# Graph attention with residual and layer norm: the key order of 32x32 block transposes, and the transfers that spread them over the partitions

**Profile.** How to read it: one execution, slowest core, us unless ns; L and a number is a source line. 1 busy time by engine, 2 the same in 40 slices (tenths; PEclk the granted TensorE clock), 3 DMA queues, 4 the chain that set the end, 5 groups by cost and what they waited for, 6 DMA issues and landing times.

```text
span 588.9 us, 15282 instructions
## 1 busy us (share of the span) xinstructions
PE 581.1 (99%) x4843; PEld 535.4 (91%) x4843; DVE 463.3 (79%) x1605; ACT 424.5 (72%) x1263; POOL 474.2 (81%) x421
## 2 busy tenths in 40 slices
PE   8999999999999999999999999999999999999996
PEld 8999999999999999999999999999999999999975
DVE  5769777788777797777797777887777987777976
ACT  5887786677786677776677866777866777766782
POOL 0889888888788987888878888887889878888773
PEclk9999999999999999999999999999999999999999
DMA  8256466666565665556665555665666756565672
GB/s 265 69 134 165 109 167 159 160 178 145 148 159 159 159 179 138 154 158 159 165 153 152 158 158 158 177 146 148 160 158 160 182 135 154 153 167 140 165 185 82
DMA packets 69976, 91.56 MB, mean 155 GB/s; under 512 B 10305, under 2 KB 65857, under 8 KB 69953
## 3 DMA queue, kind: packets, MB, share of 16 engines
q1 hardware_dynamic: 69952, 91.27, 58.9%
HBM read 29.89 MB, written 12.58 MB: 72 GB/s over the span
## 4 chain that ended last, share of the span: by engine, by line
PE 97%; DVE 1%; DMA 1%; issue 0%; SPq 0%; POOLq 0%; POOL 0%; ACT 0%; DVEq 0%
PE bank_s L294 53%; PE bank_c L294 16%; PE bank_c L355 14%; PE bank_s L338 13%; DMA wk_raw<-wk_dram 1%; PE bank_s L434 0%; PE bank_c L441 0%; PE bank_s L441 0%; DVE probs L639 0%; DVE ctx_lo L651 0%; POOLq L39 0%; DVE stats L675 0%; DVE wk_lo L623 0%; DVE y L670 0%; POOL rstd L831 0%
## 5 line engine op out<-in xcount | busy, mean ns | idle before, releaser
L824 POOL TENSOR_TENSOR probs<-probs,inv 128x512 f32<-128x512 f32 x192 | 198.2, 1042 | 88.8 <-DVE inv L646 85.8
L639 DVE CUSTOM_DVE_ANT_0 probs<-bank_s,mask 128x256 f32<-128x256 f32 x384 | 141.3, 418 | 97.4 <-PE bank_s L338 97.4
L495 ACT ACTIVATE probs<-probs,least 128x256 f32<-128x256 f32 x384 | 190.7, 515 | 1.4 <-DVE least L639 1.3
L837 POOL TENSOR_TENSOR qk_lo<-qk,qk_hi 128x512 fp32r<-128x512 f32 x93 | 123.2, 1350 | 1.7 <-ACT qk_hi L521 1.7
L659 DVE STREAM_TRANSPOSE blocks<-probs 128x512 f32<-128x512 f32 x186 | 124.5, 692 | 0.0
L512 ACT ACTIVATE qk<-bank_s,bcol 128x256 f32<-128x256 f32 x96 | 45.7, 476 | 104.0 <-PE bank_s L294 104.0
L355 PE MATMUL bank_c<-probsT,v 128*64 128x256 f32 x720 | 84.3, 383 | 0.0
L294 PE MATMUL bank_s<-xT_hi,wk_hi 128*128 128x256 f32 x288 | 80.5, 279 | 0.3 <-DVE wk_lo L623 0.3
L294 PE MATMUL bank_s<-xT_lo,wk_hi 128*128 128x256 f32 x288 | 80.5, 280 | 0.0
L294 PE MATMUL bank_s<-xT_hi,wk_lo 128*128 128x256 f32 x288 | 80.4, 279 | 0.0
L294 PE MATMUL bank_s<-xT_lo,wq_hi 128*128 128x256 f32 x288 | 80.3, 280 | 0.0
(11 more groups left out here) (88 smaller groups left out, 1443.4 us busy)
## 6 DMA issues: line engine op xcount, KB each, us to landing
probsT<-blocks SPq DMA_DIRECT2D x480, 96.0 KB, 2.1
xT_raw<-xT_dram SPq DMA_DIRECT2D x32, 384.0 KB, 3.2
resid<-x_dram SPq DMA_DIRECT2D x32, 384.0 KB, 4.7
out_dram<-y SPq DMA_DIRECT2D x31, 384.0 KB, 5.1
adj_in<-adj_dram SPq DMA_DIRECT2D x32, 64.0 KB, 2.8
blocks<-blocks SPq DMA_DIRECT2D x16, 96.0 KB, 2.1
wq_raw<-wq_dram SPq DMA_DIRECT2D x3, 192.0 KB, 4.6
wk_raw<-wk_dram SPq DMA_DIRECT2D x3, 192.0 KB, 4.7
```

What stands on the lines that cost most here:

```text
L495: e = act.activation(probs[:, h, j, :], probs[:, h, j, :], ACT.Exp, bias=least[:, h, j:j + 1], scale=-1.0, accum_out=total[:, h, j:j + 1])
L639: m = dve.tensor_tensor_reduce(probs[:, h, j, :], score_bank(h, par)[:, j * T:(j + 1) * T], mask[par][:, j, :], -SCALE, LEAST_START, ALU.a ...
L824: pool.tensor_tensor(probs[:, h], probs[:, h], inv[:, h, :].unsqueeze(2).to_broadcast((P, J, T)), ALU.mult).then_inc(probs_done[h], 1)
L837: pool.tensor_tensor(qk_lo[:, c], qk[:, c], qk_hi[:, c].bitcast(F32), ALU.subtract).then_inc(qk_done[c], 1)
```

**Timings so far.**

| what | value |
|---|---|
| time, median of three runs | 590.78 us |
| the profiled execution: time, span | 591.12 us, 588.9 us |
| TensorE matmul busy | 581.1 us, 99% of the span |
| VectorE busy | 463.3 us, 79% |
| ScalarE busy | 424.5 us, 72% |
| GpSimd busy | 474.2 us, 81% |
| one steady slot (chain pieces at 302.72 and 320.59 us) | 17.87 us |
| mean granted TensorE clock | 0.998 of full speed |
| landing of one 96 KB move, of one 384 KB load of xT, from issue | 2.1 us, 3.2 us |

**Task.**

```python
q, k, v = heads(x @ Wq + bq), heads(x @ Wk + bk), heads(x @ Wv + bv)
scores = einsum('bhqd,bhkd->bhqk', q, k) / sqrt(64)
probs = softmax(scores + where(adj, 0.0, -9e15), axis=-1)
ctx = einsum('bhqk,bhkd->bhqd', probs, v)      # needs probs with keys on the partitions
x = layernorm(x + (ctx @ Wf + bf))
```

**Change tried.** The key that a transpose block takes as its row a, for quadrant r, is now 4a + r of each 128 keys, where it was 32r + a. A transpose therefore reads every fourth key, and block r of partition a belongs on partition 4a + r. One transfer then takes the 32 partitions of source quadrant i, with their four blocks each, to all 128 partitions. The layout of `blocks` puts the quadrant outside the key half, so that a source partition is contiguous; `moved_late` views the same memory in the old order of dimensions. The semaphore counts follow the number of transfers.

```diff
-        blocks = pair("blocks", [P, J, QUADS, HEADS, J, BLOCK])
+        blocks = pair("blocks", [P, QUADS, J, HEADS, J, BLOCK])
...
-        moved_late = blocks[1]
+        moved_late = blocks[1][:].rearrange("p r k h j b -> p (r k h j b)").rearrange(
+            "p (k i h j b) -> p k i h j b", k=J, i=QUADS, h=HEADS, j=J)
...
-            return n * (8 * QUADS * QUADS) + 8 * QUADS * QUADS * (2 - par)
+            return n * (8 * QUADS) + 8 * QUADS * (2 - par)
...
                 for i in range(QUADS):
-                    for r in range(QUADS):
-                        sp.dma_start(to[r * BLOCK:(r + 1) * BLOCK, :, i].rearrange("p k h j b -> p k (h j b)"),
-                                     blocks[par][i * BLOCK:(i + 1) * BLOCK, :, r].rearrange("p k h j b -> p k (h j b)")
-                                     ).then_inc(moved[par], 16)
+                    sp.dma_start(to[:, :, i].rearrange("p k h j b -> p k (h j b)"),
+                                 blocks[par][i * BLOCK:(i + 1) * BLOCK].rearrange("p r k h j b -> p (r k) (h j b)")
+                                 ).then_inc(moved[par], 16)
...
-                t = dve.transpose(blocks[par][:, :, :, h].rearrange("p k r j b -> p j (k r) b"),
-                                  probs[:, h].rearrange("p j (m a) -> p j m a", a=BLOCK))
+                t = dve.transpose(blocks[par][:, :, :, h].rearrange("p r k j b -> p j k r b"),
+                                  probs[:, h].rearrange("p j (k a r) -> p j k r a", k=J, a=BLOCK))
```

**Effect.** Slower: a run takes 2.8% more time than it did.

The changed kernel took 606.75 us (five runs, 606.65 to 608.48) against 590.78 us before: 1.0279 times the time before, 95% interval 1.0265 to 1.0294, or 15.97 us slower. The profiled execution took 608.48 us, its span 606.3 us, at a mean granted TensorE clock of 0.996. Two of the five executions, this one among them, took 608.3 to 608.5 us at a clock of 0.995 and 0.996, the other three 606.7 us at 0.999 and 1.000.

A forecast was written before the change was run, and what follows sets the result against it. TensorE, with 97% of the chain that ended last, was taken as the bound. Up to some 8 us a batch of queue time lay off the path, expected gain 0, so 590.8 us stayed, range 590.0 to 597.5.

The forecast's parts named there:

- TensorE doesn't wait for the blocks, so fewer moves bring nothing.: Moves of blocks: the last lands near 324.2 us, 2.7 us before the context reads them; expected gain 0.
- Four moves of 384 KB end at worst 12.8 us after the first is issued.: Sync engine's queue: four moves end near 316 to 325 us, at worst four times xT's 3.2 us load.
- The likeliest case is a transpose at the old 0.69 us, and all stays hidden.: VectorE's transposes: strided reads keep 0.69 us each, hidden by 3.08 us of waiting; no change, 590.8 us, chance 0.50.
- If the read is slow, a transpose gains 0.55 us, six gain 3.3, and 0.2 to 0.3 us a batch don't fit.: Rival on VectorE: six transposes add 3.3 us against 3.08 idle; 6 to 8 us over 28 batches, about 597; chance 0.4.
- The last divide comes 1.65 us late against 1.1 us of slack, and the batch loses 0.2 to 0.3 us.: Same rival, GpSimd's last divide: behind three slower transposes, 1.65 us late against 1.1 slack; part of the 0.2 to 0.3.

**Why the prediction was wrong.**

The prediction said 590.8 us, no change, in a range of 590.0 to 597.5; the kernel took 606.75 us. The main cause: reading single floats 16 bytes apart made each of VectorE's six transposes a batch 0.40 us longer, and that pushed the mask and the normalisations beside GpSimd's subtractions for the low parts of q and k, where they grew by 1.26 us a batch; together they exceeded VectorE's 3.08 us of idle time a batch by about 0.54 us, and a batch went from 17.87 to 18.41 us.

- *TensorE doesn't wait for the blocks, so fewer moves bring nothing.* Right. With the four large moves kept and a dense read the kernel took 590.56 us, 0.9995 times the time before. With the sixteen moves kept and only the read strided it took 608.52 us: the read brings the whole loss.
- *Four moves of 384 KB end at worst 12.8 us after the first is issued.* They did. The four were issued within 6.00 us and landed at most 7.0 us after issue; the last, issued 4.1 us into the stretch, was in by 11.1 us. The sixteen before took 10.24 us to issue plus 2.1 us to land, 12.3 us. What the queue gained, the larger transfers gave back in flight.
- *The likeliest case is a transpose at the old 0.69 us, and all stays hidden.* This is the first step that failed. With every fourth key read it takes 1.10 us, whichever moves go with it; with every second key it takes 0.69 us. The Trainium skill (Advanced Engine Details and Errata, SBUF Cachelines) says that reads need at least two hits on a 16-byte line to run at full rate. By that rule, 8 bytes apart is free and 16 is not, and the traces agree: 693 and 1,096 ns. No run has a step of 12 bytes, so another limit between 8 and 16 bytes would look the same.
- *If the read is slow, a transpose gains 0.55 us, six gain 3.3, and 0.2 to 0.3 us a batch don't fit.* The mechanism, VectorE filling up, was the right one; its sum was wrong twice. The 0.55 us had no row behind it: the transposes gained 0.40 us each, 2.4 a batch, which would have fitted into 3.08 us. The step that failed, and that put the time outside the range, is that nothing else on VectorE would grow, a term set to nothing without a reason. From its start to the start of the next operation the mask went from 0.53 to 1.05 us; the two normalisations went from 1.85 us, behind which VectorE waited, to 2.59 us. Added up: 2.42 + 0.52 + 0.74 = 3.7 us, less 3.08 idle, is 0.6 us; measured 0.54. The trace of the kernel before already had the sign of it: of the two normalisations, the same operation on the same shape, one took 0.48 us and the other, beside GpSimd's first low part, 1.44.
- *The last divide comes 1.65 us late against 1.1 us of slack, and the batch loses 0.2 to 0.3 us.* This sum doesn't hold by its own numbers: 1.65 against 1.1 would be 0.55 us a batch, some 15 us, and that this is near the measured loss would have been luck. The path is right in kind and small. Three slow transposes delay the divide by 1.2 us; with the strided read for the three heads ahead of that divide alone, and no growth of mask or normalisation, the kernel took 593.28 us, 2.1 us more than the kernel before beside it.

How the parts were told apart: with the strided read for the three late heads alone, mask and normalisation grew in full (1,038 and 1,334 ns), but the sum stayed under the idle time, and the kernel took 590.65 us. With all six strided and the normalisations replaced by operations of their old length that don't grow beside GpSimd, it took 592.77 us. So six slow transposes without the normalisations' growth cost 2 us, and the whole growth with three slow transposes costs nothing; only six with the growth overrun the batch. The run with the replaced normalisations keeps the mask's growth, and no run removed that alone.

Why mask and normalisation grow: the two runs with three strided heads have the same transposes to do. Where VectorE alone comes later, the mask takes 1,038 ns: it starts 0.54 us after the first of GpSimd's low parts (at 327.91 us, 1.29 us long) and ends 0.28 us behind it. Where GpSimd comes as much later, the mask takes 472 ns on average. In the changed kernel each of the three operations starts while a low part runs and ends just behind it: the mask 0.28 us behind the first, the normalisations 0.22 us behind the second and 0.21 us behind the third, which ends at 320.29 us. Before, only the second normalisation did so. The Trainium skill (SBUF — State Buffer, Who interferes with whom) says that a scalar operation of VectorE on one tensor, as these are, can take both port pairs, one of which it shares with GpSimd, and that whoever comes second is blocked until the other's instruction ends. The traces agree in these ends, and in that transposes and statistics kept their lengths beside GpSimd; the ports themselves are in no trace.

**What to carry to other kernels.**

Look at the stride in bytes before trading transfers for an access pattern: for a VectorE transpose a step of 8 bytes was free, and one of 16 bytes made it 58% longer. When an engine has idle time, the load to set against it is the longer operation plus what its delay does to the operations behind it; look for those that already run longer beside another engine, and at what that engine will be doing at the new time. An operation with two lengths in one trace, as the normalisation here with 0.48 and 1.44 us, is the sign. And a queue that is busy for 10 us of an 18 us batch is worth nothing to relieve while its result isn't waited for.

**What the runs showed of the hardware.**

- A 32x32 block transpose of 128x512 floats on VectorE: 692 ns dense, 693 ns with floats 8 bytes apart, 1,094 to 1,096 ns with floats 16 bytes apart. The extra 0.40 us is 0.8 ns for each of the 512 elements of a partition, not a doubling.
- The scalar operation that makes the mask (128x512, bytes to floats) took 0.38 us beside GpSimd's operations of one column, and 1.02 us when it started during one of its 128x512 subtractions; the normalisation (128x384) took 0.48 and 1.31 to 1.45 us. The long ones ended 0.21 to 0.29 us behind the end of the subtraction that ran when they started. The low parts themselves hardly grew (1,350 to 1,384 ns).
- A 384 KB move between partitions took 6.4 us to land (median, four in a batch) and one of 96 KB 2.1 us (sixteen in a batch). Behind two large ones the third issue took 2.72 us on the queue, where a small one took 0.6. A load of xT behind them landed in 5.5 us in place of 3.2, which no engine waited for once the loop was running.
